# Attention scores from bf16 parts in two products instead of one float32r product, and chunk loops in place of unrolled chunks

## The chip, the core and the metric

The kernel is one program on one core of a Trainium2 chip. The metric is the device time of one execution in microseconds (us). TensorE does the matrix products (the profile shows its matmuls as PE and its weight loads as PEld), VectorE is DVE, ScalarE is ACT, GpSimd is POOL, SyncE is SP; here SP issues all DMAs.

## The reference, cut to what matters

The whole reference is four layers of a vision network on x of shape (4, 48, 48, 128); the change is in one of them, the attention of layer 2, which takes some 1.8 of 11 milliseconds:

```python
q, k, v = split(x @ w_qkv)            # 4 images, 2304 tokens, 4 heads of 32
q = q / norm(q, over tokens)          # l2norm_axis1
k = k / norm(k, over tokens)
attn = softmax(10 * q @ k.T)          # 2304 x 2304 for each head and image
out = (attn @ v) @ w_out + b_out
```

## The kernel before

`attention` (line 1901) goes over the B = 4 images. The four heads of an image are taken as two pairs. For each image `project_heads` (line 2023) makes q and k, transposed (channels on partitions, S = 2304 tokens along the free dimension), scales them by the norms, and cuts each into a high part (`high`, float32r, a format of 32 bits that TensorE takes in one pass) and a rest (`qk`).

`pair_of_heads` (line 2074) does two jobs side by side: it attends for the pair `pair`, and it prepares the next pair, `build`. SP first copies the parts of `build` from SBUF to SBUF into `packs`: in three groups of 32 partitions, queries are (high, high, low) and keys (high, low, high), so that one matmul over 96 partitions gives high·high + high·low + low·high. That is 2 heads x 6 = 12 DMAs of 32 partitions x 9216 bytes (STEPS, line 2082). Partition 96 holds minus the largest score of each query on the query side and 1 on the key side, so that the attending matmul over 128 partitions subtracts the maximum too; the partitions above it are zero.

The maxima of `build` come from 216 matmuls in a pass (18 tiles of 128 queries x 2 heads x 6 pieces of 384 keys, line 2106), each followed by a DVE reduce (line 2186) out of three PSUM banks in turn. Then DVE negates them, TensorE turns them, and they go through DRAM into partition 96.

The attending goes over 6 chunks of 384 queries, and in each over 18 tiles j of 128 keys. In the order of TensorE one step is:

```python
apply(j)                       # 2 float32 matmuls, probs x v, waits for the exponential of j
maxima(...)                    # one, if this chunk has maxima left
score(j + 2)                   # 2 float32r matmuls, one for each head
maxima(...); maxima(...)       # two more
```

`apply` is float32 and runs as two passes for each head (4 matmuls in the trace); the two heads write different halves of the columns. ACT takes the exponential of each score (128 x 768, line 2168) and at a chunk's end copies the sum out (`kept`, line 2172); DVE divides. Chunks 1 to 4 carry 48 maxima each (3 in each of 16 steps), chunk 5 carries 24 (8 steps), chunk 0 none. All six chunks are written out by a Python loop (`chunks`, line 2095).

An image's order is: a pass for pair 0 (building pair 1), `project_heads` of the next image, a pass for pair 1 (building pair 0 of the next image), `output`. There are 8 attending passes, 7 of them with building; one more pass at the start (`attend_pair(None, 0)`) only builds, and its copies are waited for in the open. Blocks are separated by barriers of all engines. `project_heads` runs 4 times, always in the open; its last work is, for q and then k, a `tensor_scalar` and a `scalar_tensor_tensor` over 128 x 2304 on DVE. Ahead of everything POOL clears `packs` in a block of its own (lines 1949 to 1954).

Of the kernel before, what the change touches and what calls it, by code (L numbers as in the profile page):

```python
# [6 lines left out]
P = 128  # L7
# [1893 lines left out]
def attention(nc, X, xt_dram, max_dram, w):  # L1901
# [11 lines left out]
    with ExitStack() as ctx:  # L1913
# [11 lines left out]
        packs = sb("packs", [P, 2, 2, 2, S], F32R)  # L1925
        high = sb("high", [P, 2, S], F32R)
# [5 lines left out]
        top, topT = sb("top", [P, 2 * NT_, NCH]), sb("topT", [P, P])  # L1932
# [24 lines left out]
        s1 = Signals(nc, "at1", "loaded made kept own squared rooted")  # L1957
# [3 lines left out]
        held = dict(ps=ps, packs=packs, high=high, top=top, neg=neg, topT=topT, ident=ident, max_dram=max_dram, v=v,  # L1961
# [52 lines left out]
QUERIES, KEYS = range(2)  # L2014
HIGH, LOW = range(2)
ROWS = {QUERIES: (HIGH, HIGH, LOW), KEYS: (HIGH, LOW, HIGH)}
# [6 lines left out]
def project_heads(nc, s, b, vv):  # L2023

    ps, high, xb, qk, vn, ssq, scale, wqkv, xt_dram = (vv[n] for n in "ps high xb qk vn ssq scale wqkv xt_dram".split())
    R = R_ORDER
    with nc.Block() as block:
# [19 lines left out]
        def _(act):  # L2047
            for n in range(12):
                act.wait_ge(s["made"], n + 1)
                act.activation(qk[:, n // NCH, (n % NCH) * R:(n % NCH + 1) * R], ps_bank(ps, n % 4)[:, 0:R], ACT.Copy).then_inc(s["kept"], 1)  # L2050
                if n % NCH == NCH - 1:
                    m = n // NCH
                    act.wait_ge(s["kept"], n + 1)
                    act.activation(high[:, m, :], qk[:, m, :], ACT.Square, accum_out=ssq[:, m:m + 1]).then_inc(s["squared"], 1)
            act.wait_ge(s["squared"], 2)
            act.activation(scale[:, :], ssq[:, :], ACT.Sqrt).then_inc(s["rooted"], 1)

        @block.vector
        def _(dve):
# [9 lines left out]
            for m in range(2):  # L2069
                ch.link(dve.tensor_scalar(high[:, m, :], qk[:, m, :], scale[:, m:m + 1], None, ALU.mult))  # L2070
                dve.scalar_tensor_tensor(qk[:, m, :].bitcast(F32R), qk[:, m, :], scale[:, m:m + 1], high[:, m, :], ALU.mult, ALU.subtract)


def pair_of_heads(nc, s, pair, build, vv):
# [3 lines left out]
    ps, packs, high, qk, top, neg, topT, ident, max_dram = (vv[n] for n in "ps packs high qk top neg topT ident max_dram".split())  # L2078
# [3 lines left out]
    STEPS = 2 * (len(ROWS[QUERIES]) + len(ROWS[KEYS]))  # L2082

    def at_least(eng, sem, n):
        if n > 0:
            eng.wait_ge(sem, n)

    def maxima_groups(c):

        if build is None or c == 0:  # L2090
            return []
        tiles = range(4 * c - 4, 4 * c) if c < NCH - 1 else range(4 * c - 4, NT_)
        return [((2 * t + h) * NCH + u, t, h, u) for t in tiles for h in range(2) for u in range(NCH)]

    def chunks(eng, body):
        for c in range(NCH):
            body(c)

    with nc.Block() as block:
        @block.tensor  # L2100
        def _(pe):
            def maxima(group):
# [3 lines left out]
                pe.matmul(ps_bank(ps, 5 + u % 3)[:, 0:R], packs[0:96, build, QUERIES, h, tile * P:(tile + 1) * P], packs[0:96, build, KEYS, h, u * R:(u + 1) * R], start=True, stop=True).then_inc(s["mmade"], 1)  # L2106
# [5 lines left out]
            def attend(c):  # L2112
                base = c * NT_
                groups = maxima_groups(c)
                if groups:
# [21 lines left out]
                for j in range(NT_):  # L2137
# [9 lines left out]
                    if build is not None and c == NCH - 1 and j == 12:  # L2147
# [30 lines left out]
        def _(dve):  # L2178
# [9 lines left out]
            def negate():  # L2188
# [3 lines left out]
                dve.tensor_copy(topT[:, :].bitcast(F32R), ps_bank(ps, 5)[:, 0:P]).then_inc(s["copied"], 1)  # L2192

            def divide(c):
                for group in maxima_groups(c):
                    reduce(group)
                if build is not None and c == NCH - 1:
                    negate()
                dve.wait_ge(s["kept"], c + 1)
# [4 lines left out]
                for h in range(2):  # L2204
                    at = (2 * pair + h) * DH
                    ins = dve.tensor_tensor(OT[at:at + DH, c * R:(c + 1) * R], kept[64 * h:64 * h + DH, :], inv[64 * h:64 * h + DH, :], ALU.mult)
                ins.then_inc(s["divided"], 1)

# [10 lines left out]
        def _(sp):  # L2219
            if build is not None:  # L2220
                for h in range(2):
                    at = (2 * build + h) * DH
                    for kind, rows in ROWS.items():
                        for group, part in enumerate(rows):
                            source = high[at:at + DH, kind, :].bitcast(F32) if part == HIGH else qk[at:at + DH, kind, :]
                            sp.dma_start(packs[32 * group:32 * group + DH, build, kind, h, :].bitcast(F32), source).then_inc(s["packed"], 16)
# [3 lines left out]
                sp.dma_start(packs[96:97, build, QUERIES, :, :].rearrange("a h s -> a (h s)").bitcast(F32), max_dram.rearrange("(a m) p -> a (m p)", a=1)).then_inc(s["placed"], 16)  # L2230
# [443 lines left out]
def metaformer(nc, w, out):  # L2674
# [7 lines left out]
    x1, x2, rows, channels, maxima = scratch("x1", [T, C]), scratch("x2", [T, C]), scratch("rows", [T, C]), scratch("channels", [P, T]), scratch("maxima", [2 * NT_, P])  # L2682
# [136 lines left out]
```

## Time and profile before

| | us |
|---|---|
| three runs | 10975.85, 11005.59, 10999.52 |
| median of the three | 10999.52 |
| the profiled execution, its own time | 10975.85 |
| its span from first to last instruction | 10973.2 |
| attention's passes, from the first copies into `packs` to the start of the last division | 8178.6 to 9970.2 |

In the profile PE is busy for 80% of the span, DVE 65%, ACT 41%, POOL 38%, and the mean granted clock of TensorE is 0.883 of 2.4 GHz. These are averages over about twenty stages with different limits, so what a change in attention does is read from attention's stretch alone. A busy PE time is the sum of overlapping matmuls, from the start of the first to the modelled end of the last; the distance from one matmul's start to the next's is what each costs in a stream.

### The profile page before, as it was taken

The page shows a single profiled execution, that of the slowest core. Times are in us where ns is not written, and L with a number is a line of the kernel's source. Part 1 is how long each engine was busy: PE and PEld are TensorE (multiplying, and loading weights), DVE is VectorE, ACT ScalarE, POOL GpSimd, SP SyncE. Part 2 cuts the span into 40 slices and gives each one's busy share as a digit, 9 for nine tenths or more (in the row PEclk, how much of TensorE's full clock was granted, in tenths as well). Part 3 has the DMA queues.
Part 4 walks back from the last instruction along what each step waited for, and adds up shares of the span by engine and source line. Part 5 has one row for each costly group of instructions (what it writes and reads, how often), then busy time and mean ns, then how long its engine had stood idle before and what let it go on. Part 6 is the DMA issues. An engine that isn't in the chain of part 4 may idle for free. (4 is left out here: it accounts for less than half of the span.)

```text
span 10973.2 us, 129990 instructions
## 1 busy us (share of the span) xinstructions
PE 8763.3 (80%) x40940; PEld 6119.3 (56%) x40988; DVE 7147.3 (65%) x9356; ACT 4537.1 (41%) x8457; POOL 4131.6 (38%) x2893
## 2 busy tenths in 40 slices
PE   4777777777777777599999999778749889997567
PEld 2334343434343434499999999767624444443445
DVE  6999799979997999454444444421237567653446
ACT  4666466656665666322222222122313444444221
POOL 3999599959995999111111111000000000000001
PEclk8898899889988888799999999866958999998678
DMA  3445344434443444100000000121220100002010
GB/s 122 155 158 159 101 156 159 159 102 157 158 157 103 155 159 156 36 10 13 14 11 14 10 13 14 52 47 31 80 80 14 31 18 14 18 14 114 22 29 17
DMA packets 330624, 831.77 MB, mean 76 GB/s; under 512 B 35954, under 2 KB 110358, under 8 KB 316380
## 3 DMA queue, kind: packets, MB, share of 16 engines
q1 hardware_dynamic: 330020, 824.08, 23.9%
q8 instruction: 335, 5.49, 0.2%
q14 instruction: 269, 2.20, 0.1%
HBM read 757.47 MB, written 37.90 MB: 72 GB/s over the span
## 5 line engine op out<-in xcount | busy, mean ns | idle before, releaser
L669 POOL TENSOR_TENSOR ss_work<-ss_dtu,ss_ringb 128x768 f32<-128x768 f32 x1536 | 2754.4, 1816 | 3.8
L557 PE MATMUL ss_ps<-ss_work,ss_ident 128*128 128x512 f32 (+1 forms) x6144 | 2365.9, 537 | 265.9 <-DVE ss_work L640 160.0
L557 PEld LDWEIGHTS ss_ps<-ss_work,ss_ident 128*128 128x128 f32 x6144 | 1245.0, 209 | 1165.0 <-issue 759.2
L653 DVE TENSOR_TENSOR_SCAN ss_work<-ss_ps,ss_last,ss_work 128x768 f32<-128x768 f32 x1024 | 1801.2, 1798 | 0.0
L582 ACT ACTIVATE ss_ps<-ss_dt,ss_a_neg 128x768 f32<-128x768 f32 x1536 | 1370.7, 892 | 174.3 <-DVE ss_work L653 167.4
L640 DVE TENSOR_TENSOR ss_work<-ss_work,ss_ps 128x1280 f32<-128x1280 f32 x768 | 1126.6, 1467 | 131.3 <-ACT ss_ps L582 111.9
L1169 ACT ACTIVATE stu_XT<-cv_ps 128x384 fp32r<-128x384 f32 x768 | 376.9, 491 | 1779.5 <-DVE cv_ps L1216 1331.5
L2186 DVE TENSOR_REDUCE at_top<-at_ps 128x1 f32<-128x384 f32 x1728 | 878.4, 551 | 167.8 <-PE at_ps L2106 165.8
L2168 ACT ACTIVATE at_probs<-at_ps 128x768 f32<-128x768 f32 x864 | 694.6, 810 | 707.5 <-PE at_ps L2122 706.9
L653 DVE TENSOR_TENSOR_SCAN ss_work<-ss_ps,ss_work 128x768 f32<-128x768 f32 x512 | 870.9, 1737 | 63.2 <-POOL ss_work L669 63.2
L1210 DVE TENSOR_TENSOR stu_XT<-cv_ps,stu_XT 128x384 fp32r<-128x384 f32 x768 | 427.8, 557 | 637.2 <-ACT stu_XT L1169 637.2
L1605 POOL MEMSET c_pooled<- 128x2048 f32 x2 | 3.6, 1806 | 2102.8 <-POOLq L59 2102.8
L2129 PE MATMUL at_ps<-at_probs,at_v 128*64 128x384 f32 x3456 | 756.5, 516 | 31.0 <-ACT at_probs L2168 28.9
L1078 POOL TENSOR_TENSOR cv_near<-cv_raw,cv_one 128x768 fp32r<-128x768 f32 (+1 forms) x32 | 46.9, 1466 | 1896.7 <-PE cv_ps L1103 1888.3
L529 PE MATMUL ss_ps<-ss_dtr,ss_dtw 64*128 64x192 f32 (+1 forms) x736 | 292.1, 485 | 549.5 <-DVE ss_work L640 519.5
L676 POOL TENSOR_TENSOR ss_work<-ss_work,ss_ringc 128x256 f32<-128x256 f32 x768 | 560.8, 730 | 234.3 <-DVE ss_work L653 225.0
L1103 PE MATMUL cv_ps<-cv_near,stu_u_high 128*128 128x384 f32 (+2 forms) x3072 | 635.1, 296 | 0.0
L2106 PE MATMUL at_ps<-at_packs 96*128 96x384 f32 x1728 | 581.7, 413 | 31.6 <-DMA at_packs<-at_high 31.6
L529 PEld LDWEIGHTS ss_ps<-ss_dtr,ss_dtw 64*128 64x128 f32 x736 | 119.9, 202 | 859.3 <-DVE ss_work L640 770.1
L1216 DVE TENSOR_TENSOR cv_ps<-cv_ps,cv_shared 128x384 f32<-128x384 f32 x512 | 289.9, 566 | 447.0 <-PE cv_ps L1103 447.0
L1120 PE MATMUL cv_ps<-stu_XT,cv_eff_high 128*128 128x144 f32 (+3 forms) x3072 | 577.5, 282 | 0.2 <-issue 0.2
L591 ACT ACTIVATE ss_ps<-ss_ringc 128x512 f32<-128x512 f32 x768 | 461.7, 601 | 253.8 <-DVE ss_work L640 211.1
(535 smaller groups left out, 15562.9 us busy)
## 6 DMA issues: line engine op xcount, KB each, us to landing
ss_ringb<-scan_rows SPq DMA_DIRECT2D x768, 384.0 KB, 3.7
ss_ringc<-scan_rows SPq DMA_DIRECT2D x768, 384.0 KB, 3.7
c_w<-in_l_ffn_w SPq DMA_DIRECT2D x64, 1024.0 KB, 7.0
at_packs<-at_high SPq DMA_DIRECT2D x64, 288.0 KB, 5.4
cv_raw<-in_l_ffn_phi_odd SPq DMA_DIRECT2D x16, 576.5 KB, 3.6
cv_raw<-in_l_ffn_phi_even SPq DMA_DIRECT2D x16, 576.0 KB, 4.2
ffa_rows<-rows SPq DMA_DIRECT2D x16, 576.0 KB, 6.3
at_packs<-at_qk SPq DMA_DIRECT2D x32, 288.0 KB, 5.4
```

The lines of the kernel that those rows point to most:

```text
L557: ins = pe.matmul(acc[:, d * WIN + a:d * WIN + e], ident[:, :], weighed[:, t % DEEP, d, a:e], start=False, stop=n == NST - 1, skip_group_c ...
L582: act.activation(decay[d], dt[:, i % 2, d, :], ACT.Exp, scale=a_neg[:, SECTIONS[i][0], d, n:n + 1]).then_inc(s["decayed"], 1)
L640: dve.tensor_tensor(weighed[:, t % DEEP, :, 0:SPLIT], hid[:, t % DEEP, :, 0:SPLIT], bc(spread_c[:, None, :], [P, D2, SPLIT]), ALU.mult).th ...
L653: dve.tensor_tensor_scan(hid[:, t % DEEP, d, ::step], decay[d][:, ::step], drive[:, t % DEEP, d, ::step], start, ALU.mult, ALU.add).then_i ...
L669: pool.tensor_tensor(drive[:, t % DEEP, d, :], dtu[:, t // NST % 2, d, :], ringb[:, t % RING, :], ALU.mult).then_inc(s["driven"], 1)
L676: pool.tensor_tensor(weighed[:, t % DEEP, :, SPLIT:WIN], hid[:, t % DEEP, :, SPLIT:WIN], bc(ringc[:, t % RING, None, SPLIT:WIN], [P, D2, W ...
L1103: ins = pe.matmul(ps[:, bank, off:CW], blocks(a, g, parity), taps[kind][f][:, ::-1][:, from_:from_ + CW - off], start=start and g == 0 and ...
L1120: ins = pe.matmul(ps[:, 4 + c, lo:hi], (eff_high, eff_low)[a][:, kind, seg, :], (uk_high, uk_low)[f][:, (NCW * n + c) % SLOTS, lo:hi], sta ...
L2106: pe.matmul(ps_bank(ps, 5 + u % 3)[:, 0:R], packs[0:96, build, QUERIES, h, tile * P:(tile + 1) * P], packs[0:96, build, KEYS, h, u * R:(u ...
L2129: ins = pe.matmul(acc[64 * h:64 * h + 64, 0:R], v[:, j, 2 * pair + h, :, :].rearrange("p a d -> p (a d)"), probs[:, j % 3, h, :], start=j ...
L2168: act.activation(probs[:, j % 3, :, :], ps[:, 2 * (j % 2):2 * (j % 2) + 2, 0:R], ACT.Exp).then_inc(s["weighed"], 1)
L2186: dve.tensor_reduce(top[:, bass.ds(tile + h * NT_, 1), u], ps_bank(ps, 5 + u % 3)[:, 0:R], AX.X, ALU.max).then_inc(s["reduced"], 1)
```

## The change

The parts are now bf16. q and k are each cut into three bf16 parts (0, 1, 2) in `parts`, and `packs` has four packs for each pair of heads in place of two. The first product takes four groups of 32 partitions, the second two groups and, at partition 64, the maximum; partitions 64 to 127 of the second packs are cleared first. Each score is the sum of two matmuls into the same bank. The maxima use the first product alone, now over 128 partitions. `project_heads` gets an ACT copy (part 1) and a DVE `tensor_tensor` (part 2) for q and for k. The copies into `packs` are 24 of half the bytes instead of 12. The maxima's way through DRAM is bf16. Independently of that, chunks 1 to 4 become the body of a loop on each engine (`Fori(1, NCH - 1)`), so that addresses and the values waited for are computed in registers.

```diff
-        packs = sb("packs", [P, 2, 2, 2, S], F32R)
-        high = sb("high", [P, 2, S], F32R)
+        packs = sb("packs", [P, 2, 4, 2, S], BF16)
+        parts = sb("parts", [P, 2, 3, S], BF16)
...
-                    pool.memset(packs[96:P, p, :, :, :].bitcast(F32), 0.0).then_inc(c0["cleared"], 1)
+                    pool.memset(packs[64:P, p, Q_SECOND, :, :], 0.0)
+                    pool.memset(packs[64:P, p, K_SECOND, :, :], 0.0).then_inc(c0["cleared"], 1)
...
-                    pool.memset(packs[96:97, p, KEYS, :, :].bitcast(F32), 1.0)
+                    pool.memset(packs[64:65, p, K_SECOND, :, :], 1.0)
...
+Q_FIRST, K_FIRST, Q_SECOND, K_SECOND = range(4)
+ROWS = {Q_FIRST: [(0, 0), (1, 0), (2, 1), (3, 1)], K_FIRST: [(0, 0), (1, 1), (2, 0), (3, 1)],
+        Q_SECOND: [(0, 0), (1, 2)], K_SECOND: [(0, 2), (1, 0)]}
...
+            for m in range(2):
+                act.wait_ge(s["centred"], m + 1)
+                act.activation(parts[:, m, 1, :], qk[:, m, :], ACT.Copy).then_inc(s["lowered"], 1)
...
-                ch.link(dve.tensor_scalar(high[:, m, :], qk[:, m, :], scale[:, m:m + 1], None, ALU.mult))
-                dve.scalar_tensor_tensor(qk[:, m, :].bitcast(F32R), qk[:, m, :], scale[:, m:m + 1], high[:, m, :], ALU.mult, ALU.subtract)
+                ch.link(dve.tensor_scalar(parts[:, m, 0, :], qk[:, m, :], scale[:, m:m + 1], None, ALU.mult))
+                dve.scalar_tensor_tensor(qk[:, m, :], qk[:, m, :], scale[:, m:m + 1], parts[:, m, 0, :], ALU.mult, ALU.subtract).then_inc(s["centred"], 1)
+            for m in range(2):
+                dve.wait_ge(s["lowered"], m + 1)
+                dve.tensor_tensor(parts[:, m, 2, :], qk[:, m, :], parts[:, m, 1, :], ALU.subtract)
...
     def chunks(eng, body):
-        for c in range(NCH):
+        body(0)
+        with eng.Fori(1, NCH - 1) as c:
             body(c)
+        body(NCH - 1)
...
-                pe.matmul(ps_bank(ps, 5 + u % 3)[:, 0:R], packs[0:96, build, QUERIES, h, tile * P:(tile + 1) * P], packs[0:96, build, KEYS, h, u * R:(u + 1) * R], start=True, stop=True).then_inc(s["mmade"], 1)
+                q = packs[:, build, Q_FIRST, h, bass.ds(tile * P, P)] if not isinstance(tile, int) else packs[:, build, Q_FIRST, h, tile * P:(tile + 1) * P]
+                pe.matmul(ps_bank(ps, 5 + u % 3)[:, 0:R], q, packs[:, build, K_FIRST, h, u * R:(u + 1) * R], start=True, stop=True).then_inc(s["mmade"], 1)
...
-                        ins = pe.matmul(ps_bank(ps, 2 * (j % 2) + h)[:, 0:R], packs[:, pair, KEYS, h, j * P:(j + 1) * P],
-                                        packs[:, pair, QUERIES, h, c * R:(c + 1) * R], start=True, stop=True)
+                        for q, k in ((Q_FIRST, K_FIRST), (Q_SECOND, K_SECOND)):
+                            ins = pe.matmul(ps_bank(ps, 2 * (j % 2) + h)[:, 0:R], packs[:, pair, k, h, j * P:(j + 1) * P],
+                                            packs[:, pair, q, h, bass.ds(c * R, R)], start=q == Q_FIRST, stop=q == Q_SECOND)
...
-                            source = high[at:at + DH, kind, :].bitcast(F32) if part == HIGH else qk[at:at + DH, kind, :]
-                            sp.dma_start(packs[32 * group:32 * group + DH, build, kind, h, :].bitcast(F32), source).then_inc(s["packed"], 16)
+                            m = 0 if kind in (Q_FIRST, Q_SECOND) else 1
+                            sp.dma_start(packs[32 * group:32 * group + DH, build, kind, h, :], parts[at:at + DH, m, part, :]).then_inc(s["packed"], 16)
```

## Rows read from the trace of the kernel before

**Rows 1.** The page: span of the profiled execution.
```profile
span 10973.2 us, 129990 instructions
```

**Rows 2.** Windows: stretch, length, busy us of PE, PEld, DVE, ACT, POOL, clock, DMA share.
```profile
8306.00:8334.00 28.00, 27.26 (x109) 10.30 (x110) 0.00 (x0) 15.78 (x20) 0.00 (x0) 0.87 0.62 127
8334.00:8368.00 34.00, 33.37 (x159) 17.75 (x160) 28.32 (x52) 15.43 (x20) 0.00 (x0) 1.00 0.00 1
9866.00:9966.00 100.00, 96.77 (x434) 35.97 (x432) 17.43 (x20) 60.06 (x77) 0.00 (x0) 1.00 0.00 1
```

**Rows 3.** The score matmuls' line: count, ns min/median/max, first and last start.
```profile
L2122 PEld LDWEIGHTS at_ps<-at_packs x1728: 186/190/338, 8306.2 to 9963.5; 128*128 128x128 f32 x192
L2122 PE MATMUL at_ps<-at_packs x1728: 331/338/690, 8306.2 to 9963.6; 128*128 128x384 f32 x192
```

**Rows 4.** Timeline of a step without maxima: start us, duration us, engine, line.
```profile
8315.39 0.62 PE L2122 MATMUL at_ps<-at_packs 128*128 128x384 f32 x2
...
8315.93 0.87 PE L2129 MATMUL at_ps<-at_probs,at_v 128*64 128x384 f32 x4
...
8316.73 0.45 PE L2122 MATMUL at_ps<-at_packs 128*128 128x384 f32 x1
```

**Rows 5.** Timeline of a step with three maxima, PE alone.
```profile
8342.72 0.44 PE L2106 MATMUL at_ps<-at_packs 96*128 96x384 f32 x1
8343.00 0.51 PE L2122 MATMUL at_ps<-at_packs 128*128 128x384 f32 x2
...
8343.81 0.87 PE L2129 MATMUL at_ps<-at_probs,at_v 128*64 128x384 f32 x4
8344.60 0.44 PE L2106 MATMUL at_ps<-at_packs 96*128 96x384 f32 x1
```

**Rows 6.** Timeline: two bf16 matmuls of 512 columns at full clock.
```profile
1436.95 0.59 PE L547 MATMUL ss_ps<-ss_zero 128*128 128x512 bf16 x2 [3.32 <-ACT ss_y L603]
```

**Rows 7.** Timeline: five float32r matmuls of 512 columns, the first and the last.
```profile
10857.64 0.40 PE L2601 MATMUL moe_ps<-moe_ew_high,moe_stage_high 128*128 128x512 f32 x1
...
10858.57 0.40 PE L2601 MATMUL moe_ps<-moe_ew_high,moe_stage_high 128*128 128x512 f32 x1
```

**Rows 8.** The bf16 weight loads of line 547, ns min/median/max.
```profile
L547 PEld LDWEIGHTS ss_ps<-ss_zero x144: 95/114/152, 174.2 to 4341.1; 128*128 128x128 bf16 x144
```

**Rows 9.** Timeline of the passage from one chunk to the next.
```profile
8367.58 0.86 PE L2122 MATMUL at_ps<-at_packs 128*128 128x384 f32 x4
8368.14 1.51 ACT L2168 ACTIVATE at_probs<-at_ps 128x768 f32<-128x768 f32 x2 [0.72 <-PE at_ps L2122]
...
8369.09 0.87 PE L2129 MATMUL at_ps<-at_probs,at_v 128*64 128x384 f32 x4 [0.65 <-ACT at_probs L2168]
```

**Rows 10.** Timeline near the end of one `project_heads`.
```profile
8522.11 2.12 ACT L2054 ACTIVATE at_high<-at_qk 128x2304 fp32r<-128x2304 f32 x1
...
8527.98 2.62 DVE L2071 SCALAR_TENSOR_TENSOR at_qk<-at_qk,at_scale,at_high 128x2304 fp32r<-128x2304 f32 x1
```

**Rows 11.** Two memsets: POOL's clearing of `packs`, and a bf16 tile of 128x512.
```profile
L1951 POOL MEMSET at_packs<- x2: 7772/7772/7772, 8120.5 to 8128.2; 32x9216 f32 x2
...
L311 DVE MEMSET ss_zero<- x1: 272/272/272, 97.0 to 97.0; 128x256 uint32 x1
```

**Rows 12.** Copies into `packs` in a chunk 0: issue time, ns min/median/max (4 more from `qk`).
```profile
L2226 SPq DMA_DIRECT2D at_packs<-at_high x8: 532/1403/1477, 8306.5 to 8320.3; - x8
```

**Rows 13.** Timeline: DVE instructions of a loop, two register operations ahead of each.
```profile
10809.76 3.44 DVE L2619 SCALAR_TENSOR_TENSOR x<-moe_ps,moe_gates,x 128x128 f32 x13
```

**Rows 14.** PE's backward branches, ns min/median/max; windows of one pass of each loop.
```profile
L1400 PEldq COMPARE_BRANCH  x8: 76/208/208, 7347.2 to 7654.6; - x8
...
L1148 PEldq COMPARE_BRANCH  x15: 83/3611/3911, 4927.1 to 7050.5; - x15
...
7369.90:7390.80 20.90, 18.84 (x146) 17.08 (x145) 3.34 (x6) 8.76 (x14) 0.00 (x0) 0.92 0.00 0
4931.00:5078.90 147.90, 147.73 (x991) 147.73 (x992) 73.35 (x139) 30.50 (x63) 23.41 (x18) 1.00 0.04 13
```

More of the change, by code:

```diff
@@ L1931, in attention @@
         ssq, scale = sb("ssq", [P, 2]), sb("scale", [P, 2])
-        top, topT = sb("top", [P, 2 * NT_, NCH]), sb("topT", [P, P])
+        top, topT = sb("top", [P, 2 * NT_, NCH]), sb("topT", [P, P], BF16)
         neg = sb("neg", [P, P])
@@ L2023, in project_heads @@
 def project_heads(nc, s, b, vv):
-    ps, high, xb, qk, vn, ssq, scale, wqkv, xt_dram = (vv[n] for n in "ps high xb qk vn ssq scale wqkv xt_dram".split())
+    ps, parts, xb, qk, vn, ssq, scale, wqkv, xt_dram = (vv[n] for n in "ps parts xb qk vn ssq scale wqkv xt_dram".split())
     R = R_ORDER
@@ L2081, in pair_of_heads @@
     acc = ps_bank(ps, 4)
-    STEPS = 2 * (len(ROWS[QUERIES]) + len(ROWS[KEYS]))
+    STEPS = 4 * len(ROWS[Q_FIRST]) + 4 * len(ROWS[Q_SECOND])
+    tiles = {c: [] for c in range(NCH)}
+    if build is not None:
+        tiles = {0: [], 5: [16, 17]}
     def at_least(eng, sem, n):
-        if n > 0:
+        if not isinstance(n, int) or n > 0:
             eng.wait_ge(sem, n)
     def maxima_groups(c):
-        if build is None or c == 0:
+        if build is None or (isinstance(c, int) and c == 0):
             return []
-        tiles = range(4 * c - 4, 4 * c) if c < NCH - 1 else range(4 * c - 4, NT_)
-        return [((2 * t + h) * NCH + u, t, h, u) for t in tiles for h in range(2) for u in range(NCH)]
+        if isinstance(c, int) and c == NCH - 1:
+            return [((32 + 2 * t + h) * NCH + u, 16 + t, h, u) for t in range(2) for h in range(2) for u in range(NCH)]
+        return [(c * (8 * NCH) + ((2 * t + h - 8) * NCH + u), c * 4 + (t - 4), h, u) for t in range(4) for h in range(2) for u in range(NCH)]
     def chunks(eng, body):
-        for c in range(NCH):
+        body(0)
+        with eng.Fori(1, NCH - 1) as c:
             body(c)
+        body(NCH - 1)
     with nc.Block() as block:
@@ L2114, in attend @@
                 groups = maxima_groups(c)
-                if groups:
+                if build is not None and isinstance(c, int) and c == NCH - 1 or groups:
                     pe.wait_ge(s["packed"], 16 * STEPS)
@@ L2146, in attend @@
                         maxima(group)
-                    if build is not None and c == NCH - 1 and j == 12:
+                    if build is not None and isinstance(c, int) and c == NCH - 1 and j == 12:
                         turn()
@@ L2196, in divide @@
                     reduce(group)
-                if build is not None and c == NCH - 1:
+                if build is not None and isinstance(c, int) and c == NCH - 1:
                     negate()
+                ch.enter(c, 2)
                 dve.wait_ge(s["kept"], c + 1)
@@ L2223, in _ @@
                     for kind, rows in ROWS.items():
-                        for group, part in enumerate(rows):
-                            source = high[at:at + DH, kind, :].bitcast(F32) if part == HIGH else qk[at:at + DH, kind, :]
-                            sp.dma_start(packs[32 * group:32 * group + DH, build, kind, h, :].bitcast(F32), source).then_inc(s["packed"], 16)
+                        for group, part in rows:
+                            m = 0 if kind in (Q_FIRST, Q_SECOND) else 1
+                            sp.dma_start(packs[32 * group:32 * group + DH, build, kind, h, :], parts[at:at + DH, m, part, :]).then_inc(s["packed"], 16)
                 sp.wait_ge(s["copied"], 1)
@@ L2680, in tokens @@
         return ap.rearrange("(g p t) c -> p g t c", p=P, t=2)
-    x1, x2, rows, channels, maxima = scratch("x1", [T, C]), scratch("x2", [T, C]), scratch("rows", [T, C]), scratch("channels", [P, T]), scratch("maxima", [2 * NT_, P])
+    x1, x2, rows, channels, maxima = scratch("x1", [T, C]), scratch("x2", [T, C]), scratch("rows", [T, C]), scratch("channels", [P, T]), scratch("maxima", [2 * NT_, P], BF16)
     with nc.sbuf_tensor("m0_xt", [P, T], F32) as XT:
```

18 lines of the change are left out of this document (8 added, 10 removed).

## The prediction

> **What bounds the kernel now.** I read the page first: the three engines' shares are averages over stages, and no single group of attention fills the span [rows 1]. So I went to the windows of attention alone. In a chunk 0, in a chunk 1 and in the last pass PE is busy for 97 to 98% of the time, DVE for 0 to 83%, ACT for 45 to 60% [rows 2], and the clock is at its upper level (2.4 GHz) except in a pass's first steps. The reader is to see that PE has almost no holes here, while every other engine has.
>
> Busy is no proof, as matmuls overlap, so the timeline of two steps follows. Without maxima a step (2 scores, 2 applies) lasts from 8315.39 to 8316.73, 1.345 us [rows 4]. With three maxima it lasts from 8342.72 to 8344.60, 1.88 us [rows 5]. The difference is 0.535 for three matmuls: 0.178 us for each float32r matmul of 384 columns in the stream, of which 0.160 is columns (384 at 2.4 GHz). The exponentials come in pairs of 1.51 us on ACT, 0.8 each [rows 9], and DVE with all its reduces is busy for 28.3 of 34 us [rows 2], so neither sets the step. From the maximum's start to the first score is 0.28 us instead of 0.178 [rows 5]: after the applies, which use half the columns, the first full weight load is not hidden, about 0.1 us in each step. So the stream of PE sets attention's time: any matmul added to a step lengthens it by its columns, unless it lands in a hole.
>
> **The change part by part.** The profiled execution took 10975.85 us and its span is 10973.2 [rows 1], so 2.6 us lie around it. The median of the runs shown is 10999.5, 23.7 above the profiled one.
>
> *Price of a bf16 matmul.* Two bf16 matmuls of 512 columns at full clock last 0.59 us together, of which one alone is 0.379; the starts are 0.216 apart, that is 0.213 of columns and 2.5 ns [rows 6]. Float32r matmuls of 512 columns start (10858.57 - 10857.64)/4 = 0.2325 apart, 19 ns over the columns [rows 7]. So bf16 does not halve the time: float32r already takes one column a cycle. At 384 columns I take 0.160 + 0.0025 = 0.1625 for bf16; the upper bound is float32r's 0.178. The bf16 weight load takes 95 to 114 ns where float32r's takes 186 to 190 [rows 3, 8], so the exposed one shrinks by about 0.08; its bounds are 0 and 0.09.
>
> *Scores.* 2 x 0.178 become 4 x 0.1625: +0.294 in each of the 864 steps (1728 matmuls [rows 3] over 2), less 0.08 for the exposed load: +0.214, so a bare step goes from 1.345 to 1.56. *Maxima.* They stay as many, each 0.0147 cheaper; a step with three goes from 1.88 to 1.88 + 0.294 - 0.08 - 0.044 = 2.05. There DVE's reduces and ACT's 0.8 fit all the better: no engine takes over the bound.
>
> *Passage between chunks.* There PE waits: its four scores start at 8367.58, the exponential at 8368.14, the next apply at 8369.09 [rows 9]. The second pair of scores lies in that wait (0.65 us of idle before the apply), so its extra 0.29 is hidden there. If that cover were gone it would cost 40 x 0.29 = 12 us.
>
> By chunk: chunks 1 to 4 with maxima, 18 x 0.214 - 48 x 0.0147 - 0.29 = 2.86 each, 28 of them, 80 us. Chunk 5 with 24 maxima, 3.2 each, 7 of them, 22 us. Chunk 0, 18 x 0.214 and about 0.7 more because its first steps run at the lower clock [rows 2], 4.6 each, 8 of them, 37 us. The last pass's chunks 1 to 5, 3.56 each, 18 us. Sum 157 us. The pass that only builds has as many matmuls as before, none of them longer: 0.
>
> *`project_heads`.* The new ACT copies are as long as the square there, 2.12 us. The new DVE tensor_tensor has 2304 elements and two inputs, like the scalar_tensor_tensor with 2.62 [rows 10]; I take 2.5. The first ACT copy lies under DVE's work for k; the second starts when the last old DVE instruction ends and lies under the first tensor_tensor; the second tensor_tensor follows. So 2 x 2.5 = 5.0 us at the end of a block that a barrier closes, with nothing beside it, 4 times: +20 us. Lower bound 4 x 4.2 = 17 us, if ACT's 2.12 set both; upper bound 4 x 7.4 = 30 us, if the first cut of q and of k, which has one input and is at most half as long now, rises to 2.6 with a bf16 output.
>
> *Clearing.* POOL's clear takes 7.77 us twice for 9216 four-byte elements, 0.84 ns each. A bf16 tile of 512 columns was cleared as 256 words [rows 11]. Now four clears of 4608 bf16 values, 2304 words: 4 x 1.94 = 7.8 instead of 15.5, in a block that waits for POOL: -8 us. By elements it would be 0.
>
> *Copies.* 24 issues of half the bytes instead of 12 of about 1.40 us [rows 12]. The first of those takes 0.53 and the later ones 1.4, so they wait for the transfer, not for the issue: half the bytes should take about half, 17 us as before. In 7 passes they lie under chunk 0, 28 us long [rows 2] and now 4.6 longer, with SP's issue order otherwise unchanged (the maxima's way through DRAM comes late in the pass and stays behind them). In the opening pass they are in the open: 0, at most +17.
>
> *Loops.* A wait or an address that depends on c costs a register operation in the sequencer. On DVE an instruction with two of them starts every (3.44 - 0.34)/12 = 0.258 us [rows 13], so one costs at most 0.13. PE has per step at most 3 x 2 for the maxima, 4 for the scores' addresses and 2 for waits: 12, up to 1.5 us, under a step of 2.05 and run ahead while PE streams. ACT has 2 per step beside 0.8 of 1.56. They show only in the chain from score to exponential to apply at a chunk's start, about 0.2 us in 40 chunks: +8 us, bounds 0 and 20. The backward branch: PE's is 0.208 us in a loop of some 290 matmuls and loads, and 3.6 in one of some 1980 [rows 14]; the new body has 18 x 16 + 48 x 2 = 384 of them and some 130 register operations. I take the short one, hidden, as the body is nearer to the first.
>
> The Trainium skill bears on this last point, and it speaks both ways. "Runtime: NRT & Kernel Launch", section Instruction fetch mechanics, says that PE's instruction memory holds 2048 instructions, and further down that a taken branch out of a window of two blocks of 256 stalls until the target is fetched. By the first the body fits and the branch is free; by the second, with 512 instructions, it stalls. Our two loops agree with the first at both ends and leave the second open between 290 and 1980.
>
> The sum: 157 + 20 - 8 + 0 + 8 = +177 us on 10975.85 is 11,153; beside the median of the runs, 23.7 above, 11,176. I give 11,175.
>
> **The rivals.**
> (a) A bf16 matmul costs in this stream what float32r's does (0.178) and the load stays exposed. For it: the 19 ns of float32r have no cause that the trace shows. Against it: rows 6. Price: 4968 bf16 matmuls (4 x 864 + 1512) x 0.0155 = 77, and 864 x 0.08 = 69: 11,320. Chance 0.06.
> (b) PE's sequencer becomes the bound in the looped steps, at 2.35 us instead of 2.05: 448 steps x 0.3 = 134: 11,310. Against it: no step of PE in the trace's loops is that slow. Chance 0.08.
> (c) The branch stalls 3.6 us less a lead of about 1.2, three times in each of 8 passes: 24 x 2.4 = 58: 11,233. It decides where a body outgrows what PE holds. The page's second rule is this rival. Chance 0.08.
> (d) Each copy keeps its 1.4 us although it has half the bytes: 24 x 1.4 + 5.5 = 39 us against a chunk 0 of 32, 7 x 7 = 49, and 17 in the opening pass: 11,240. Against it: the first issues take 0.5. Chance 0.05.
> (e) Not slower: the holes at the change between full and half-column weights are made by weight loads, and with short loads all of them close. Per step they are 1.88 - 5 x 0.178 - 0.64 (the applies' columns, 4 passes of 320 ns, two side by side) = 0.35 us [rows 5]. It decides at 0.294 saved per step; with all 0.35 gone, -0.056 x 864 = -48, and +20 of the rest: 10,971. Against it: a load is only 0.19 in length and one of three holes is of that kind. Chance 0.05.
>
> **How the numbers follow.** The sum has 0.68, with its own range of 11,135 to 11,225 (upper ends of project_heads, loops, copies; lower ends of the clearing and of the passage). With (c) and (d) in it, 11,110 to 11,280 holds about 0.8; (a), (b) and (e) stay outside. Within 0.3% (33 us) a measurement of this kernel can't tell a change from none. Slower by more: all but (e), 0.95; (e) splits into 0.02 faster and 0.03 the same.
>
> **What would show it.** PE's busy share stays at 96% or more in chunks 1 to 4. Bare steps are 1.56 us apart and looped ones with three maxima 2.05; a pass with building grows by about 19 us. If 2.2 stands there, look at the distance of two scores (0.1625 or 0.178), then for idle ahead of them put down to issue (b). PE's branch in the new loop at 0.2 us denies (c), at 3.6 supports it. Steps 0 and 1 of chunk 1 waiting for a DMA into `packs` would be (d). `project_heads` ends with two DVE instructions of 2.5 us. I am wrong as a whole if a step is not longer by about two matmuls.

## The result: 172.6 us slower, 11,163.6 us, and the profile after

The changed kernel takes 11,163.55 us (median of 4 runs, 11,156.3 to 11,178.2); the kernel before, run beside it, takes 10,990.97 (median of 4). The ratio is 1.0161, with a 95% interval of 1.0144 to 1.0178: slower, by +172.6 us where +177 was forecast. The time of 11,163.6 lies 11 us under the forecast 11,175, inside its range. The profiled execution of the changed kernel is its slowest run, 11,187.0. Its span is 212 us longer than that of before (11185.2 against 10973.2, [rows 1]). Of these some 30 us lie ahead of attention, in stages whose code is the same; attention itself grows by 178 (from the start of the clearing to the end of the last exponential).

The page of the changed kernel:

```profile
span 11185.2 us, 139472 instructions
```

Windows of it, with the columns of [rows 2]: a chunk 0, a chunk 1 and a stretch of the last pass.

```profile
8340.50:8371.50 31.00, 30.90 (x149) 10.07 (x148) 0.07 (x1) 16.11 (x20) 0.00 (x0) 0.92 0.55 115
8371.80:8408.70 36.90, 36.12 (x193) 13.87 (x192) 29.22 (x53) 14.91 (x20) 0.00 (x0) 1.00 0.00 1
...
10030.00:10100.00 70.00, 68.70 (x356) 22.68 (x355) 13.07 (x15) 37.07 (x48) 0.00 (x0) 1.00 0.00 0
```

PE is at least as full as before, 98 to nearly 100%. A chunk with maxima now lasts 37 us instead of 33.6, and DVE has much the same work in it (29.2 us). The score matmuls have doubled and their weight loads are half as long (98 ns, [rows 3] had 190):

```profile
L2140 PEld LDWEIGHTS at_ps<-at_packs x3456: 95/98/152, 8340.3 to 10172.5; 128*128 128x128 bf16 x192
L2140 PE MATMUL at_ps<-at_packs x3456: 322/326/528, 8340.3 to 10172.7; 128*128 x128, 128*128 128x384 bf16 x64
```

PE's timeline of a bare step, from apply to apply (answering to [rows 4]), and then of a step with three maxima, from maximum to maximum ([rows 5]):

```profile
8349.64 0.82 PE L2140 MATMUL at_ps<-at_packs 128*128 128x384 bf16 x4
...
8350.39 0.87 PE L2147 MATMUL at_ps<-at_probs,at_v 128*64 128x384 f32 x4
...
8351.95 0.87 PE L2147 MATMUL at_ps<-at_probs,at_v 128*64 128x384 f32 x4
...
8421.62 0.34 PE L2123 MATMUL at_ps<-at_packs 128*128 128x384 bf16 x1
8421.79 0.81 PE L2140 MATMUL at_ps<-at_packs 128*128 x4
8422.44 0.49 PE L2123 MATMUL at_ps<-at_packs 128*128 128x384 bf16 x2
...
8423.66 0.34 PE L2123 MATMUL at_ps<-at_packs 128*128 128x384 bf16 x1
```

A bare step is 8351.95 - 8350.39 = 1.56 us (1.552 over a whole chunk), one with maxima 8423.66 - 8421.62 = 2.04. The matmuls stand 0.65 / 4 = 0.1625 apart (8421.79 to 8422.44 for four). From a maximum's start to the first score there are now 0.17 us, where [rows 5] had 0.28: the extra 0.1 us ahead of the first score, which the prediction put down to an exposed weight load, is gone.

The end of `project_heads` ([rows 10]):

```profile
8582.96 2.12 ACT L2061 ACTIVATE at_parts<-at_qk 128x2304 bf16<-128x2304 f32 x1 [4.78 <-DVE at_qk L2076]
8584.30 2.62 DVE L2076 SCALAR_TENSOR_TENSOR at_qk<-at_qk,at_scale,at_parts 128x2304 f32<-128x2304 f32 x1
8586.83 5.02 DVE L2079 TENSOR_TENSOR at_parts<-at_qk,at_parts 128x2304 bf16<-128x2304 f32 x2
8586.95 2.12 ACT L2061 ACTIVATE at_parts<-at_qk 128x2304 bf16<-128x2304 f32 x1 [1.86 <-DVE at_qk L2076]
```

The clearing on POOL ([rows 11]) and the copies ([rows 12]), ns min/median/max:

```profile
L1951 POOL MEMSET at_packs<- x2: 3933/3934/3934, 8151.2 to 8158.9; 64x4608 bf16 x2
```

```profile
L2246 SPq DMA_DIRECT2D at_packs<-at_parts x192: 507/602/1877, 8213.6 to 9802.5; - x192
```

Four clears of 3.93 us make 15.7, where the two of 7.77 made 15.5: nothing was gained. A copy takes 0.60 us to issue instead of 1.40; in a chunk 0 the 24 issues last 16.5 us where the 12 lasted 15.2. PE's branch in the new loop ([rows 14]):

```profile
L2111 PEldq COMPARE_BRANCH  x32: 76/208/225, 8407.2 to 10145.6; - x32
```

The passage from a chunk in the loop to the next one, through the loop's top, and then the passage out of the loop ([rows 9]):

```profile
8444.06 0.10 PEld L2123 LDWEIGHTS at_ps<-at_packs 128*128 x1 [0.37 <-DVE at_top L2204]
8444.70 1.09 PEld L2140 LDWEIGHTS at_ps<-at_packs 128*128 128x128 bf16 x8 [0.55 <-issue]
...
8445.65 1.51 ACT L2186 ACTIVATE at_probs<-at_ps 128x768 f32<-128x768 f32 x2 [1.62 <-PE at_ps L2140]
...
8517.99 0.10 PEld L2123 LDWEIGHTS at_ps<-at_packs 128*128 x1 [0.37 <-DVE at_top L2204]
8518.29 1.10 PEld L2140 LDWEIGHTS at_ps<-at_packs 128*128 128x128 bf16 x8 [0.20 <-issue]
...
8519.17 1.51 ACT L2186 ACTIVATE at_probs<-at_ps 128x768 f32<-128x768 f32 x2 [1.21 <-PE at_ps L2140]
```

At the loop's top the first score's weight load starts 0.64 us after the last maximum's, at the exit 0.30; the exponential follows 1.59 and 1.18 us after that last maximum. So a turn costs about 0.4 us of "issue", time in which the engine waits for nothing that the profile shows. The records of PE's sequencer fill this time. Behind the last maximum's weight load at 8444.06 come the branch, then a move and two register operations (8444.41, 8444.51 and 8444.61), then the score's load at 8444.70:

```profile
L2111 PEldq COMPARE_BRANCH  x1: 208/208/208, 8444.1 to 8444.1; - x1
```

### The profile page after: what moved, and what is told of

Its sections match the earlier page's. It is cut to its first block and busy times, and to the rows that moved or that the text cites. A ratio compares the mean times of both kernels' runs of the same rounds, so it can differ in the third digit from the quotient of the medians.

```text
span 11185.2 us, 139472 instructions
## 1 busy us (share of the span) xinstructions
PE 8980.1 (80%) x42716; PEld 6002.8 (54%) x42716; DVE 7179.1 (64%) x9364; ACT 4559.6 (41%) x8465; POOL 4134.1 (37%) x2895
## 5 line engine op out<-in xcount | busy, mean ns | idle before, releaser
L2204 DVE TENSOR_REDUCE at_top<-at_ps 128x384 f32 (+1 forms) x1728 | 888.7, 552 | 259.3 <-PE at_ps L2123 259.2
L2140 PE MATMUL at_ps<-at_packs 128*128 (+1 forms) x3456 | 710.3, 331 | 76.0 <-PEq L59 58.8
L2147 PE MATMUL at_ps<-at_probs,at_v 128*64 128x384 f32 x3456 | 752.5, 514 | 15.6 <-ACT at_probs L2186 13.5
```

The lines of the kernel that those rows point to most:

```text
L2147: ins = pe.matmul(acc[64 * h:64 * h + 64, 0:R], v[:, j, 2 * pair + h, :, :].rearrange("p a d -> p (a d)"), probs[:, j % 3, h, :], start=j ...
L2204: dve.tensor_reduce(top[:, bass.ds(tile + h * NT_, 1), u], ps_bank(ps, 5 + u % 3)[:, 0:R], AX.X, ALU.max).then_inc(s["reduced"], 1)
```

## The experiments

Chunk and step lengths below are differences of the exponentials' starts, medians over the passes; a pass's length goes from its first exponential to the end of its last.

**One product left out.**

```diff
-for q, k in ((Q_FIRST, K_FIRST), (Q_SECOND, K_SECOND)):
+for q, k in ((Q_FIRST, K_FIRST),):
```

> The changed kernel with the second product of each score left out (so the scores lack the maximum's row and the third parts); its operands are still made, copied and cleared. Theory: two matmuls of 0.1625 us leave each step, 1.552 to 1.23 and 2.04 to 1.715 us; 864 x 0.325 = 281 less the 40 passages between chunks where it was hidden (13) is 268 off 11,163.6: about 10,895. Rival A (the added time is not the second product's columns but the loops, the copies, project_heads or the type): 11,060 or more. Rival B (another engine is just behind PE): steps with maxima stop at DVE's 28.3 us of a chunk, 1.57 us a step, which 1.715 does not reach, so a step that stays above 1.8 would speak for it.

Measured 10,905.4 us, 258 less than the changed kernel (ratio to before 0.9922, 0.9905 to 0.9938). A bare step is 1.227, one with maxima 1.714, and the eight passes together are 1368.5 us instead of 1624.4. The steps come out as the theory says. The passes lose 256 us instead of 268, and the run is 10 us above the 10,895 expected. The second product alone is worth more than the whole slowdown.

**One product more.**

```diff
-for q, k in ((Q_FIRST, K_FIRST), (Q_SECOND, K_SECOND)):
+for n, (q, k) in enumerate(((Q_FIRST, K_FIRST), (Q_SECOND, K_SECOND), (Q_SECOND, K_SECOND))):
...
-    start=q == Q_FIRST, stop=q == Q_SECOND)
+    start=n == 0, stop=n == 2)
```

> The changed kernel with the second product of each score issued twice in a row, the same operands (so the scores count those terms twice). Theory: PE's stream has no hole that could take it, another 0.325 us in each step: 1.88 and 2.365 us, 268 more, about 11,432; hidden again in the 40 passages. Rival (the second matmul of an accumulation on the same bank, or a repeated weight load, costs other than its columns): step growth clearly off 0.325 us.

Measured 11,443.7 us, 280 more (ratio 1.041, 1.039 to 1.0431). PE's timeline of it:

```profile
8349.90 0.87 PE L2147 MATMUL at_ps<-at_probs,at_v 128*64 128x384 f32 x4
8350.70 1.15 PE L2140 MATMUL at_ps<-at_packs 128*128 128x384 bf16 x6
8351.78 0.87 PE L2147 MATMUL at_ps<-at_probs,at_v 128*64 128x384 f32 x4
```

The step is 8351.78 - 8349.90 = 1.88 us, with maxima 2.364. One, two and three products give 1.227, 1.552 and 1.877: two matmuls of 0.1625 us each time, on a straight line. The passes grow by 263 us, near the 268 expected; the other 17 lie outside them, and their cause stays open. In a step PE's stream has no slack on either side of the changed kernel.

**bf16 with one product.** The kernel before with bf16 operands: the cut of q and k gives two bf16 parts, and all else stays.

```diff
-packs = sb("packs", [P, 2, 2, 2, S], F32R)
-high = sb("high", [P, 2, S], F32R)
+packs = sb("packs", [P, 2, 2, 2, S], BF16)
+parts = sb("parts", [P, 2, 2, S], BF16)
...
-dve.scalar_tensor_tensor(qk[:, m, :].bitcast(F32R), qk[:, m, :], scale[:, m:m + 1], high[:, m, :], ALU.mult, ALU.subtract)
+dve.scalar_tensor_tensor(parts[:, m, 1, :], qk[:, m, :], scale[:, m:m + 1], parts[:, m, 0, :], ALU.mult, ALU.subtract)
```

> The kernel before with its operands cut to bf16 and nothing else: one product per score over 3 x 32 rows and the maximum's row (first and second part of q and k, the products second x second and those with a third part left out), 12 copies of half the bytes, chunks written out, maxima over 96 rows. Theory (columns in PE's stream set the time, bf16 only shortens a matmul by 0.0155 us and the exposed weight load by 0.08): bare step 1.345 - 0.031 - 0.08 = 1.23 us, step with three maxima 1.88 - 0.155 = 1.72; 864 x 0.111 + 1512 x 0.0147 = 118 us off 10,991, about 10,873; clearing unchanged at 15.5 us. Rival A (bf16 is itself what costs time, by its weight loads or by its three parts in project_heads): 10,991 or more. Rival B (the score's columns count half in bf16): 0.1625 becomes 0.08, bare step 1.07, about 10,700.

Measured 10,861.9 us, 131 less than before (ratio 0.9882, 0.9865 to 0.9898): faster than both kernels. Its steps:

```profile
8318.86 0.87 PE L2129 MATMUL at_ps<-at_probs,at_v 128*64 128x384 f32 x4
8319.66 0.50 PE L2122 MATMUL at_ps<-at_packs 128*128 128x384 bf16 x2
8320.09 0.87 PE L2129 MATMUL at_ps<-at_probs,at_v 128*64 128x384 f32 x4
```

1.23 us a bare step, 1.72 with maxima. The eight passes take 1355.8 us where they took 1468.7, 113 less: the type saves what the two prices said, and it is the count that costs. Another 10 us come from the opening pass, from the first copy to the first exponential (118.9 us instead of 128.8), where twelve copies of half the bytes lie in the open. This kernel leaves out the products of second with second parts and all third parts.

**float32r with two products.** The kernel before with each score's matmul issued twice.

```diff
+for n in range(2):
-    ins = pe.matmul(..., start=True, stop=True)
+    ins = pe.matmul(..., start=n == 0, stop=n == 1)
```

> The kernel before, all in float32r, with each score's product issued twice (so the scores count double). Theory: two more float32r matmuls of 0.178 us per step and nothing saved: 1.345 to 1.70 and 1.88 to 2.235 us, 864 x 0.356 less 14 hidden = 294 over 10,991: about 11,285. So bf16 spares 120 us of what the doubling costs. Rival (a second matmul with its own 190 ns weight load doesn't fit under the 0.178 us of the first, so float32r pays more than columns): a step above 1.72 us, 11,310 or more.

Measured 11,264.5 us, 278 more than before (ratio 1.0253, 1.0232 to 1.0273); 1.703 us a bare step, 2.22 with maxima, so a second float32r matmul costs no more than the first and the rival falls. The eight passes of four kernels with written-out chunks part type from count: 1468.7 us (float32r, one product), 1746.7 (float32r, two), 1355.8 (bf16, one), and 1608.3 (bf16, two; the next run). The second product costs 278 us in float32r and 253 in bf16; the type gives back 113 with one product and 138 with two.

**Chunks written out.** The changed kernel without its loops.

```diff
-body(0)
-with eng.Fori(1, NCH - 1) as c:
-    body(c)
-body(NCH - 1)
+for c in range(NCH):
+    body(c)
```

> The changed kernel with its six chunks written out again, all else kept. Theory: each turn of the chunk loop costs its entry only, 0.43 us (a chunk inside the loop lasts 36.97 us, chunk 4, whose successor is outside it, 36.54), so chunks 1 to 3 of the seven passes with maxima shrink by 0.4 us each and nothing else moves: 21 x 0.43 + about 1 for the last pass = 10 us off 11,163.6, that is about 11,153. Rival A: the register operations of a looped step slow every step; then a step with three maxima is clearly under 2.04 us here and 28 chunks lose over 1 us each, 11,130 or less. Rival B: the loop costs nothing or even saves code loading; then 11,163 or more.

Measured 11,151.5 us (ratio to before 1.0147, 1.013 to 1.0164; the interval of the changed kernel overlaps it, so the trace has to tell). The copy of the accumulator on ACT comes once a chunk; its starts in the changed kernel, at the ends of chunks 1 to 4:

```profile
8406.57 0.49 ACT L2190 ACTIVATE at_kept<-at_ps 128x384 f32<-128x384 f32 x1 [1.72 <-PE at_ps L2147]
8443.53 0.49 ACT L2190 ACTIVATE at_kept<-at_ps 128x384 f32<-128x384 f32 x1 [1.72 <-PE at_ps L2147]
8480.48 0.49 ACT L2190 ACTIVATE at_kept<-at_ps 128x384 f32<-128x384 f32 x1 [1.72 <-PE at_ps L2147]
8517.47 0.49 ACT L2190 ACTIVATE at_kept<-at_ps 128x384 f32<-128x384 f32 x1 [1.72 <-PE at_ps L2147]
```

and two of them with the chunks written out:

```profile
8424.62 0.49 ACT L2188 ACTIVATE at_kept<-at_ps 128x384 f32<-128x384 f32 x1 [1.71 <-PE at_ps L2145]
8460.97 0.49 ACT L2188 ACTIVATE at_kept<-at_ps 128x384 f32<-128x384 f32 x1 [1.71 <-PE at_ps L2145]
```

36.97 us a chunk in the loop against 36.35 written out. The steps are the same, 2.040, so rival A falls. All eight passes together are 1608.3 us instead of 1624.4: 16 us, where 10 were expected. Of them 14.6 lie in the chunks with maxima; the other 1.7 lie in the chunks 0, whose stretch at the lower clock varies from run to run, so the loops are not shown to cause them. A passage written out, to compare with the two above:

```profile
8425.02 0.10 PEld L2121 LDWEIGHTS at_ps<-at_packs 128*128 128x128 bf16 x1 [0.37 <-DVE at_top L2202]
8425.10 1.18 PEld L2138 LDWEIGHTS at_ps<-at_packs 128*128 128x128 bf16 x8
...
8426.05 1.51 ACT L2184 ACTIVATE at_probs<-at_ps 128x768 f32<-128x768 f32 x2 [0.94 <-PE at_ps L2138]
```

The first score's load follows the last maximum's by 0.08 us here, by 0.30 at the loop's exit and by 0.64 at its top; the exponential follows by 1.03, 1.18 and 1.59. In the last pass, which has no maxima, chunks 1 to 3 last 28.41 in the loop and 28.42 written out: there a turn costs nothing. The same passage in that pass, through the loop's top and then written out:

```profile
10088.65 0.20 PEld L2147 LDWEIGHTS at_ps<-at_probs,at_v 128*64 128x64 f32 x4 [0.77 <-ACT at_probs L2186]
10089.45 1.09 PEld L2140 LDWEIGHTS at_ps<-at_packs 128*128 128x128 bf16 x8 [0.60 <-issue]
```

```profile
10024.90 0.20 PEld L2145 LDWEIGHTS at_ps<-at_probs,at_v 128*64 128x64 f32 x4 [0.77 <-ACT at_probs L2184]
10025.70 1.09 PEld L2138 LDWEIGHTS at_ps<-at_packs 128*128 128x128 bf16 x8 [0.60 <-issue]
```

Here too the last loads ahead of the turn wait, for an exponential. But four matmuls of the apply stand behind them, and the score's load follows 0.80 us later with the loop and without it.

**Two chunks in a turn.**

```diff
-with eng.Fori(1, NCH - 1) as c:
-    body(c)
+with eng.Fori(0, 2) as i:
+    body(i * 2 + 1)
+    body(i * 2 + 2)
```

> The changed kernel with chunks 1 to 4 in a loop of two turns of two chunks each instead of four turns of one. Chunk lengths by the exponentials so far: 36.97 in the loop, 36.54 for its last chunk, 36.36 with the chunks written out. Theory (the turn costs about 0.43 us, and the addresses worked out at a chunk's start 0.2 us): chunks 1, 3 and 4, whose successor is reached without a turn, last 36.54 and only chunk 2, before the turn, 36.97; a pass gets 2 x 0.43 shorter. Rival (register operations at each chunk's start make all of it, and the turn itself nothing): chunks 1 to 3 stay at 36.97. Second rival (the body of two chunks, twice as long, does not fit where one did): PE's backward branch takes over 1 us and chunk 2 lasts over 38.

One run, 11,161.3 us. The same copies on ACT:

```profile
8390.80 0.49 ACT L2191 ACTIVATE at_kept<-at_ps 128x384 f32<-128x384 f32 x1 [1.72 <-PE at_ps L2148]
8427.31 0.49 ACT L2191 ACTIVATE at_kept<-at_ps 128x384 f32<-128x384 f32 x1 [1.72 <-PE at_ps L2148]
8464.34 0.49 ACT L2191 ACTIVATE at_kept<-at_ps 128x384 f32<-128x384 f32 x1 [1.72 <-PE at_ps L2148]
8500.84 0.49 ACT L2191 ACTIVATE at_kept<-at_ps 128x384 f32<-128x384 f32 x1 [1.72 <-PE at_ps L2148]
```

36.51, 37.03, 36.50: only the passage that goes through a turn is long. A turn costs 0.5 us more than a passage inside the body. A passage without a turn, inside the body (36.50) or out of the loop (36.54 in the changed kernel), costs 0.15 to 0.2 more than the 36.35 of one written out. Out of the loop the next chunk's number is a constant, so an address held in a register isn't the only cause of this. The branch stays short with twice the body (longest 237 ns):

```profile
L2111 PEldq COMPARE_BRANCH  x16: 78/147/237, 8427.9 to 10124.5; - x16
```

**Clearing by words, and 96 rows.** Two edits in different stages; the queries of the second product are cut to 96 rows like its keys.

```diff
-pool.memset(packs[64:P, p, Q_SECOND, :, :], 0.0)
+pool.memset(packs[64:P, p, Q_SECOND, :, :].rearrange("p h s -> p (h s)").bitcast(F32), 0.0)
...
-packs[:, pair, k, h, j * P:(j + 1) * P]
+packs[0:96 if k == K_SECOND else P, pair, k, h, j * P:(j + 1) * P]
```

> The changed kernel with two edits in different stages: the packs are cleared as four-byte words (2304 instead of 4608 elements in each of four memsets), and the second product of a score reads 96 rows instead of 128 (the rest are zeros). Theory: POOL's clearing goes by elements whatever their width, so four memsets fall from 3.93 to about 1.97 us and the block gets 7.8 us shorter; rows cost PE nothing, steps stay at 1.552 and 2.04 us. Rival for the clearing: 3.93 each again (by bytes). Rival for the rows: the second product gets a quarter cheaper, steps of 1.47 us.

The clears, and one step with three maxima:

```profile
L1951 POOL MEMSET at_packs<- x2: 2012/2012/2012, 8144.9 to 8148.8; 64x2304 f32 x2
```

```profile
8422.12 0.34 PE L2123 MATMUL at_ps<-at_packs 128*128 128x384 bf16 x1
...
8424.17 0.34 PE L2123 MATMUL at_ps<-at_packs 128*128 128x384 bf16 x1
```

The clears take 2.01 us each instead of 3.93, 7.7 us off the four: POOL clears by elements, of two or of four bytes. The Trainium skill, "VectorE: DVE Perf Modes", section Zero memsets can be issued as uint32 (trn2), says that a memset takes one cycle per element whatever its type, and that the word form is one for the Vector engine; on POOL, 3.93 against 2.01 us agrees with the first: half the elements take half the time, though the bytes are the same. Reading 96 rows instead of 128 saves nothing; the steps are even 8 to 9 ns longer (1.560 and 2.049), which neither theory expected and no run here explains. The eight passes take 9 us more for it (1633.3 instead of 1624.4). The whole run took 11,180.1 us, one execution.

**Without the last subtractions.** The two `tensor_tensor` at the end of `project_heads` are left out, their waits kept.

> The changed kernel without the two subtractions that make the third part of q and k (the third parts then hold what the square left there, so the scores are others). Theory: both of 2.5 us stand alone at the end of a block that a barrier closes, but the ACT copy of k, 2.1 us, still has to end, so each of the four calls loses 5.0 - 2.1 + what of the copy lay under the first subtraction = 2 x 2.51 - 2.1 = about 2.9 us at least and 5.0 at most; nothing else moves. Rival (the subtractions lie beside the start of the next block or its copies): gaps between passes unchanged.

One run, 11,156.4 us. The end of the block:

```profile
8563.68 2.62 DVE L2076 SCALAR_TENSOR_TENSOR at_qk<-at_qk,at_scale,at_parts 128x2304 f32<-128x2304 f32 x1
8566.33 2.12 ACT L2061 ACTIVATE at_parts<-at_qk 128x2304 bf16<-128x2304 f32 x1 [1.86 <-DVE at_qk L2076]
```

From the last old DVE instruction's start to the end of the work are now 4.77 us (8568.45 - 8563.68) instead of 7.55 (8591.85 - 8584.30): 2.8 less. The three gaps between passes that hold a `project_heads` shrink from 44.6, 43.8 and 44.7 us to 42.1, 42.2 and 42.1. That is a little less than the 2.9 expected as the least, and denies the rival: the subtractions are in the open. The other half of the 5 us is kept by ACT's copy of k, as late and as exposed.

**bf16 applies as well.** The kernel with one bf16 product, with probabilities and v in bf16 too; the input of the projections gets a tile of its own.

```diff
-probs = sb("probs", [P, 3, 2, R_ORDER])
-v = sb("v", [P, NT_, NH, 2, DH])
+probs = sb("probs", [P, 3, 2, R_ORDER], BF16)
+xbt = sb("xbt", [P, S])
+v = sb("v", [P, NT_, NH, 2, DH], BF16)
```

> The kernel with one bf16 product, and the applies cut to bf16 too (probabilities and v; the input of the projections gets a place of its own). Theory (PE's stream was the bound and each engine's own work comes next): two scores and two applies are at most 4 x 0.1625 = 0.65 us, so ACT's exponential of 0.81 us sets a bare step (0.85 with its waits) and DVE's reduces of 0.55 us set a chunk with maxima (28.3 us busy, 29 with gaps, from 33.6). Chunk 0 about 17.5 us from 26.5 to 27, chunk 5 about 18 from 27, last pass 17.3 from 24.9: 28 x 4.6 + 7 x 9 + 8 x 9 + 5 x 7.6 = 300 off 10,991, about 10,690. Rival (the chain score, exponential, apply with its waits, not an engine's work, sets the step once PE is short): a bare step of 1.1 us or more, chunks with maxima above 30, 10,780 or more.

Measured 10,641.0 us, 346 less than before (ratio 0.9686, 0.9669 to 0.9702), the fastest here. Its bare step is 0.845 us on average. ACT sets most of it: a pair of exponentials lasts 1.53 us, and the remaining 0.16 of the pair's 1.69 ACT waits for PE. A chunk with maxima takes 27.3 us on average, 26.3 to 29.1. Windows of two such chunks, from exponential to exponential, and the timeline of the first after its divide:

```profile
8544.93:8571.83 26.90, 23.87 (x122) 8.82 (x120) 26.74 (x54) 14.89 (x19) 0.00 (x0) 1.00 0.00 1
8571.83:8600.95 29.12, 26.16 (x122) 9.42 (x120) 27.30 (x54) 14.89 (x20) 0.00 (x0) 0.88 0.00 1
```

```profile
8550.08 3.34 DVE L2187 TENSOR_REDUCE at_top<-at_ps 128x1 f32<-128x384 f32 x7
8550.69 0.10 PEld L2107 LDWEIGHTS at_ps<-at_packs 96*128 96x128 bf16 x1 [1.81 <-DVE at_top L2187]
```

In the first, DVE is busy for 26.74 of 26.90 us: it is the bound that stood behind PE. The second has the same work and lasts 2.2 us longer, with the clock at its lower level for part of it (0.88 on average). In the changed kernel no chunk with maxima shows this; here, with holes in PE's stream, one or two in each of the seven passes do. The forecast for this kernel was 50 us too slow. It took 29 us for a chunk with maxima, from 0.55 us for a reduce, and 28 x 1.7 = 47 us of the miss lie there. Seven reduces last 3.34, so one starts every (3.34 - 0.55)/6 = 0.465. Chunk 5 missed the other way, 21.15 us where 18 were forecast.

## Why the prediction was right, and where its terms missed

The path was forecast rightly: PE's stream sets attention's time, and the added matmuls lengthen it by their columns. That the sum comes within 1 us of what the trace gives is luck, because terms missed both ways. Here are the terms as forecast, and as the traces give them (before, after, and the changed kernel with its chunks written out, which parts scores from loops):

- *Price of a matmul*: 0.1625 forecast, 0.1625 measured. Exposed weight load gone: -0.08 forecast; the bare step came to 1.552 where 1.56 was forecast, so -0.087. Step with three maxima 2.05 forecast, 2.04 measured. A maximum's saving was put at 0.0147, but 0.178 - 0.1625 is 0.0155; over all of them this makes 1 us. Rivals (a) and (e) fall with this.
- *Scores and maxima*: 157 forecast; the passes grow by 1608.3 - 1468.7 = 139.6. Chunks 1 to 4: 2.86 forecast, 36.36 - 33.62 = 2.74. Chunk 5: 3.2, measured 2.93. Last pass: 3.56, measured 3.50. What is left is chunk 0: 4.6 forecast and about 3.1 measured, 12 of the 17 us. This step of the working failed, in two places. I took the hidden second score of the passage off the later chunks but not off chunk 0, which has such a passage too. In the seventh pass, whose chunk 0 has the upper clock throughout in both traces, it grows from 24.83 to 28.33 us, by the 3.5 of a chunk of the last pass. And I added 0.7 us for first steps at the lower clock. Where the clock is low the first two steps do grow by more, from 3.39 to 4.15 us in the second pass (2.32 to 2.53 at the upper clock, in the seventh). But the lower clock also ends sooner: over the eight chunks 0 it holds for some 32 us before and 22 in the kernel with its chunks written out, going by their windows' mean clock. So the seven grow by 3.1 on average. Why it ends sooner stays open.
- *Passage*: hidden, as forecast. 16 x 0.160 + 2 x 0.206 = 2.97 without it, less 0.29 is 2.68; measured 2.74.
- *`project_heads`*: +20 forecast. The three gaps between passes that hold it grow by 4.5, 4.9 and 5.5; from the clearing's start to the first copy, where the opening one lies, it is 58.1 before and 62.4 after, 4.3 more: 19.2 together. The first cut kept its 1.42 us with a bf16 output, so the upper bound did not come.
- *Clearing*: -8 forecast, nothing gained (15.5 us before, 15.6 after). This step failed. I read a DVE memset of a bf16 tile recorded as half as many words and took the same for POOL. POOL's record has 4608 bf16 elements and 0.85 ns for each, as for four-byte ones; I had named the bound of 0 and chosen the other.
- *Copies*: 0 forecast. From the first copy to the first exponential of the opening pass 128.8 us before and 128.3 after, 0.5 less. No weight load of a chunk 1 is recorded as waiting for a copy, and rival (d) falls.
- *Loops*: +8 forecast, +16.1 measured, of which 14.6 in chunks with maxima. This step failed: I looked for the cost in the addresses of each chunk's first scores (0.2 us in 40 chunks) and took the branch for hidden. The runs show 0.15 to 0.2 us for a passage that goes through no turn, and 0.4 to 0.5 more for each turn. By these records, what hides a turn is the matmul work behind the last wait ahead of it. In passes with maxima the last maximum's load waits for DVE's reduce, and behind it stands one matmul of 0.16 us, while with branch and registers the next load comes 0.64 us later. In the last pass the loads of the apply wait too, for ACT, but four matmuls stand behind them and hold the next load back for 0.80, so the turn is free. No run moved the wait by itself, so this is argued. Rival (b) falls (steps of 2.040 with and without loops), and (c): the branch took 0.208 us. The Trainium skill, "Runtime: NRT & Kernel Launch", section Instruction fetch mechanics, says that PE holds 2048 instructions, and that a taken branch out of the current window of two blocks of 256 stalls. The body of two chunks, with 384 matmuls and 384 weight loads in the trace of a turn, still branched in 0.237 us at most, so the trace agrees with a body that fits the first figure and not with a stall by the second.
- *Not in the sum*: the gaps without a `project_heads` grew by 1.5, 0.2, 1.7 and 0.5 us, 3.9 together. Of this 1.6 us is the wait of a pass's first exponential for its first score, now four matmuls instead of two (1.02 us before and 1.47 after in the last pass); the cause of the rest stays open.

139.6 + 19.2 + 0 - 0.5 + 16.1 + 3.9 = 178 against 177. The sum is nearer than its terms: scores and maxima were 17 too dear (12 of them chunk 0), and loops 8, the clearing 8 and the gaps 4 too cheap. What carried the forecast is the first step, that PE's stream has no hole and a bf16 matmul of 384 columns costs 0.1625 us of it; one product less and one more confirm this on both sides.

## What to carry to other kernels

Where the timeline shows PE's matmuls back to back, price an edit by the number of matmuls and their columns: float32r and bf16 differ by some 9% here (0.178 and 0.1625), so a second product to regain bf16's precision costs more than the type gives back, and the same type with one product gains. Before doing so, read the engine that stands next: with PE's work cut further, DVE's reduces set the chunk. By the records of these passages, a loop's turn shows where the matmul work behind the last wait ahead of it is shorter than branch and register operations (0.16 against 0.64 us here), and is free where it is longer (0.80). Look at how many matmuls stand between the last weight load that waits and the branch.

## What the runs showed of the hardware that was not expected

- POOL clears 4608 bf16 elements in 3.93 us and the same bytes as 2304 words in 2.01.
- A matmul over 96 rows in a stream of 128-row ones made the step 8 to 9 ns longer.
- DVE's reduce of 384 elements is recorded with 0.55 us, yet one starts every 0.465.
- A DVE tensor_scalar from float32 to bf16 took 1.42 us for 2304 elements, where the scalar_tensor_tensor took 2.62 and the tensor_tensor 2.51.
- PE's branch took 0.208 us, and a turn of the loop lengthened a chunk by 0.4 to 0.5 us with maxima and by nothing without.
- With bf16 applies, the granted clock fell within some chunks with maxima (0.88 on average over one of 29.12 us, against 1.00 over one of 26.90 with the same work).
